# One change, three places: the norm's roots in a feed-forward layer, the mixes at a block end, and the tail of a recurrent layer

**Trace summary.** The page is one execution under the profiler, slowest core; times in us unless marked ns, Lnnn a source line. Parts: engine busy times, 40 slices in busy tenths (PEclk is TensorE's granted clock), DMA queues, the critical chain, the costliest instruction groups (busy, mean ns, idle before and its releaser), DMA issues.

```text
span 2265.3 us, 32795 instructions; the slowest of 8 cores (2248.6 to 2265.3 us)
## 1 busy us (share of the span) xinstructions
PE 1742.3 (77%) x10292; PEld 873.8 (39%) x10488; DVE 1138.3 (50%) x1722; ACT 919.1 (41%) x1671; POOL 406.0 (18%) x428
## 2 busy tenths in 40 slices
PE   4574657546777768898999995777675799898998
PEld 2232322213444444343444442444444344343443
DVE  6987868624666664323223212566667234343423
ACT  6777775634556662202021101565665221212120
POOL 2111101114232211010100004332220102020211
PEclk9786877668999998899999997899998899999999
DMA  9301111283444265420111044244436903021111
GB/s 187 68 19 65 57 47 47 82 199 69 109 94 105 69 138 126 86 84 29 66 46 42 34 103 100 57 104 103 99 76 131 188 8 103 28 91 41 61 33 56
DMA packets 82075, 183.98 MB, mean 81 GB/s; under 512 B 6130, under 2 KB 27122, under 8 KB 81908
## 3 DMA queue, kind: packets, MB, share of 16 engines
q0 software_dynamic: 38080, 59.87, 17.5%
q1 hardware_dynamic: 43828, 122.01, 15.9%
HBM read 195.58 MB, written 46.15 MB: 107 GB/s over the span
## 4 chain that ended last, share of the span: by engine, by line
PE 57%; DVE 15%; ACT 10%; issue 9%; DMA 6%; SPq 1%; POOL 1%; DVEq 1%; ACTq 0%; POOLq 0%
PE by_l L751 13%; PE bg_l L721 12%; PE ba_l L721 12%; PE psa_l L483 7%; DVE MX_l L1017 3%; DMA YL_l<-yb 3%; PE psa_l L535 2%; PE psa_l L557 2%; PE pr L389 2%; DVE SS_l L1003 2%; ACT PTB_l L1408 2%; PE psa_l L614 2%; PE psa_l L490 2%; PE po L404 1%; DVE BS L765 1%
## 5 line engine op out<-in xcount | busy, mean ns | idle before, releaser
L721 PE MATMUL bg_l<-HB_l,W1G_l 128*128 128x512 bf16 x1378 | 339.7, 387 | 51.6 <-DVE HACT_l L1153 49.8
L1153 DVE SCALAR_TENSOR_TENSOR HACT_l<-ba_l,SMW,GE_l 128x512 bf16<-128x512 f32 x176 | 132.1, 751 | 446.9 <-PE ba_l L721 384.3
L721 PE MATMUL ba_l<-HB_l,W1G_l 128*128 128x512 bf16 x1382 | 333.1, 381 | 1.4
L1481 ACT ACTIVATE GE_l<-bg_l,SMW 128x512 bf16<-128x512 f32 x176 | 121.0, 687 | 522.6 <-PE bg_l L721 520.7
L751 PE MATMUL by_l<-W2P_l,HACT_l 128*128 128x512 bf16 x1376 | 305.3, 379 | 1.7
L721 PEld LDWEIGHTS bg_l<-HB_l,W1G_l 128*128 128x128 bf16 x1408 | 139.0, 99 | 226.1 <-issue 68.7
L1396 ACT ACTIVATE PRB_l<-psa_l,MX_l 128x640 bf16<-128x640 f32 (+4 forms) x256 | 184.4, 724 | 70.8 <-DVE MX_l L1017 63.2
L1017 DVE TENSOR_REDUCE MX_l<-psa_l 128x2 f32<-128x1280 f32 (+4 forms) x128 | 169.3, 1322 | 77.2 <-PE psa_l L540 54.3
L721 PEld LDWEIGHTS ba_l<-HB_l,W1G_l 128*128 128x128 bf16 x1408 | 138.7, 99 | 169.5 <-issue 6.0
L751 PEld LDWEIGHTS by_l<-W2P_l,HACT_l 128*128 128x128 bf16 x1408 | 137.3, 98 | 163.3
L483 PE MATMUL psa_l<-WQKV_l,HQ_l 128*128 128x512 bf16 x720 | 190.7, 415 | 11.3 <-DVE HQ_l L963 4.9
(11 more groups left out here) (148 smaller groups left out, 2441.3 us busy)
## 6 DMA issues: line engine op xcount, KB each, us to landing
W1G_l<-w1i POOLq DMA_DIRECT2D x10, 2048.0 KB, 16.5
YR_l<-ya SPq DMA_DIRECT2D x32, 512.0 KB, 3.6
yb<-YR_l SPq DMA_DIRECT2D x32, 512.0 KB, 3.5
YL_l<-yb SPq DMA_DIRECT2D x64, 256.0 KB, 4.9
YS_l<-yb SPq DMA_DIRECT2D x32, 512.0 KB, 3.4
W2P_l<-w2p POOLq DMA_DIRECT2D x10, 1024.0 KB, 33.4
XB<-x SPq DMA_DIRECT2D x16, 512.0 KB, 4.4
ya<-Z SPq DMA_DIRECT2D x16, 512.0 KB, 2.8
```

What stands on the lines that cost most here:

```text
L721: i = pe.matmul(bank[:], R.W1G[j // 4][:, kc, s_ % 8 * 128: s_ % 8 * 128 + 128], R.HB[:, kc, :], start=(kc == 0), stop=(kc == CH - 1))
L1153: v.scalar_tensor_tensor(R.HACT[:, j, :], R.BA[jp][:], smw(f"b1i{l}")[:, 2 * j:2 * j + 1], R.GE[:, jp, :], ALU.add, ALU.mult).then_inc(dve ...
L1481: s.activation(R.GE[:, jp, :], R.BG[jp][:], AF.Gelu, bias=smw(f"b1i{l}")[:, 2 * j + 1:2 * j + 2]).then_inc(act_done.sem, act_done.tick("ge ...
```

**Starting point.**

| what | before |
|---|---|
| time, median of 3 | 2266.02 us (2265.45 to 2282.13) |
| profiled execution | 2266.85 us, span of its slowest core 2265.3 us |
| spans of the cores | 2248.6 to 2265.3 us |
| granted TensorE clock, mean by core | 0.908 to 0.917 |
| TensorE busy | 1742.3 us, 77% |
| VectorE busy | 1138.3 us, 50% |
| ScalarE busy | 919.1 us, 41% |
| GpSimd busy | 406.0 us, 18% |

**Computes.**

```python
# x: (8, 2048, 1024); each core takes one x[b]
def rwkv(x):                                   # recurrent layer
    x_prev = shift(x, 1)                       # previous token
    k, v, r = mix(x, x_prev, tmk) @ Wk.T, mix(x, x_prev, tmv) @ Wv.T, mix(x, x_prev, tmr) @ Wr.T
    wkv = scan(k, v, time_decay, time_first)   # running maximum, two running sums
    return (sigmoid(r) * wkv) @ Wo.T

def layer(x, l):                               # one attention + feed-forward layer
    h = shift_token(x)                         # upper half of the features one token back
    q, k, v = split(h @ wqkv[l])               # 8 heads of 64
    q, k = rotary_xpos(l2norm(q) * qs, l2norm(k) * ks)
    x = x + local_attention(q, k, v, window=512) @ wo[l]
    h = layernorm(shift_token(x)) * lg[l] + lb[l]
    a, g = split(h @ w1[l] + b1[l])            # 2 x 2730
    return x + (a * gelu(g)) @ w2[l] + b2[l]

x = x + layernorm(rwkv(layernorm(x)))
out = x + layernorm(layer(layer(layernorm(x), 0), 1))
```

**Change tried.** In the feed-forward layer the statistics of the next block's first two tiles come at pairs 13 and 15, their roots after the last GELU; the other two tiles follow in the second product; the transposes go behind tiles 0 and 2 of it instead of 0 and 1, and the scaled copy of the transposed norm is made by ScalarE (`hb_s`) instead of VectorE, for every block but the first. In the recurrent stage, ScalarE scales the mixes 1 and 2 of the next block ahead of `y0`. The tail (tiles 10 to 15) has loops of its own: PSUM places `PK` low, `PK` high and `PO` in turn, `z` and `x1` of tiles 12 to 15 in the memory of WR and WV, `x1` on VectorE, statistics one tile ahead, six semaphores for each kind of store. The attention weights are loaded from the last step on, and the first transposes of the attention come ahead of the last output product.

```diff
@@ PSUM places and buffers
-            return PK[:, 0:1024] if g in (13, 15) else PO[:, 0:1024]
+            if g in (10, 13):
+                return PK[:, 0:1024]
+            if g in (11, 14):
+                return PK[:, 1024:2048]
+            return PO[:, 0:1024]
+        def zb(g):
+            if g < 12:
+                return Z[:, g % 2, :]
+            return WR[:, 2 * (g - 12):2 * (g - 12) + 2, :].rearrange("p c o -> p (c o)").bitcast(F32)
+        def x1b(g):
+            return X1T[:, g % 2, :] if g < 12 else WV[:, 4 + g - 12, :]
+        def xres(g):
+            return XB[:, g % 2, :] if g < 14 else XA[:, g % 2, :]
@@ def out_pe
-            elif g == 13:
-                pe.wait_ge(dve_done.sem, dve_done.at("dd", NPS - 2))
+            elif g in (10, 11):
+                pe.wait_ge(dve_done.sem, dve_done.at("dd", NPS + g - 12))
             else:
-                pe.wait_ge(dve_done.sem, dve_done.at("z", g - 2 if g > 13 else g - 1, 1))
+                pe.wait_ge(dve_done.sem, dve_done.at("z", g - 3 if g > 11 else g - 1, 1))
@@ def rwkv_pe
+                if ps == NPS + 4:
+                    pe.wait_ge(act_done.sem, act_done.at("rg", NPS - 1, 1))
+                    hq_pe(pe, 0, 0)
+                    hq_pe(pe, 0, 1)
                 if 0 <= ps - 5 < NT:
                     out_pe(pe, ps - 5)
@@ def rwkv_v
-            for ps in range(NPS + 6):
+            for ps in range(NPS):
...
+            wkv_v(v, NPS - 1)
+            ln2_v(v, 10)
+            for g in range(10, NT):
+                if g + 1 < NT:
+                    ln2_v(v, g + 1)
+                else:
+                    hq_v(v, 0, 0)
+                    hq_v(v, 0, 1)
+                z_v(v, g)
+                x1_v(v, g)
@@ def rwkv_s
                 if last:
+                    sc_s(s, 1, ps // 4 + 1)
+                    sc_s(s, 2, ps // 4 + 1)
                     if 0 <= g < NT:
                         y0_s(s, g)
-                    sc_s(s, 1, ps // 4 + 1)
-                    sc_s(s, 2, ps // 4 + 1)
+            for g in range(10, NT + 1):
+                if g < NT:
+                    rstd1_s(s, MV2[:, g % 4, :], dve_done.at("m2", g), "r2", g)
+                if g > 10:
+                    y0_s(s, g - 1)
@@ def front_g
+                if ps == NPS - 1:
+                    g.wait_ge(pe_done.sem, pe_done.at("v", NPS - 1, 1))
+                    g.wait_ge(dve_done.sem, dve_done.at("mix", 2, NF - 1))
+                    wa_g(g, 0)
+                    qz_g(g, 0)
...
+            g.wait_ge(dve_done.sem, dve_done.at("aa", NPS - 1, 1))
+            for n in range(3):
+                yt_g(g, 0, n)
+            for q in range(10, NT + 1):
+                if q == NT - 2:
+                    rt_g(g, 0, 0)
+                if q < NT:
+                    negmean_g(g, MV2[:, q % 4, :], act_done.at("r2", q), "n2", q)
+                    nz_g(g, q)
+                if q > 10:
+                    n3_g(g, q - 1)
+            yt_g(g, 0, 3)
@@ def ffn_pe
-                    if tc < 2 and fb + 1 < NF:
-                        zt_pe(pe, l, fb + 1, tc)
+                    if tc in (0, 2) and fb + 1 < NF:
+                        zt_pe(pe, l, fb + 1, tc // 2)
@@ def ffn_v
-                    if fb + 1 < NF and j in (7, 15):
-                        zs_v(v, l, fb + 1, j // 8)
-                    if fb + 1 < NF and j in (9, 17):
-                        zn_v(v, l, fb + 1, j // 8 - 1)
+                    if fb + 1 < NF and j in (13, 15):
+                        zs_v(v, l, fb + 1, 0, (j // 2 - 6,))
+                if fb + 1 < NF:
+                    zn_v(v, l, fb + 1, 0)
...
-                    if tc < 2 and fb + 1 < NF:
-                        hb_v(v, l, fb + 1, tc)
+                    if fb + 1 < NF:
+                        if tc == 0:
+                            zs_v(v, l, fb + 1, 1)
+                        elif tc == 1:
+                            zn_v(v, l, fb + 1, 1)
@@ def hb_s, def ffn_s
+        def hb_s(s, l, fb, p):
+            R = F[l]
+            for half in range(2):
+                s.wait_ge(pe_done.sem, pe_done.at("zt", l, fb, p, half))
+                for cc in range(4):
+                    c = half * 4 + cc
+                    s.activation(R.HB[:, c, p * 256:p * 256 + 256],
+                                 tp(l, fb, p, half)[:, cc * 256:cc * 256 + 256],
+                                 AF.Identity, scale=smw(f"lng{l}")[:, c:c + 1],
+                                 bias=smw(f"lnb{l}")[:, c:c + 1]
+                                 ).then_inc(act_done.sem, act_done.tick("hb", l, fb, p, half))
-                    if fb + 1 < NF and j in (7, 15):
-                        p = j // 8
-                        rstd_s(s, R, 0, 2, dve_done.at("zv", l, fb + 1, 2 * p + 1),
-                               "zr", l, fb + 1, p)
-                for tc in range(4 if l == 1 else 0):
+                if fb + 1 < NF:
+                    rstd_s(s, R, 0, 2, dve_done.at("zv", l, fb + 1, 1), "zr", l, fb + 1, 0)
+                for tc in range(4):
                     n = 4 * fb + tc
-                    rstd_s(s, R, 2 + n % 2, 1, dve_done.at("fv", n), "fr", n)
+                    if l == 1:
+                        rstd_s(s, R, 2 + n % 2, 1, dve_done.at("fv", n), "fr", n)
+                    if fb + 1 < NF:
+                        if tc == 0:
+                            hb_s(s, l, fb + 1, 0)
+                            rstd_s(s, R, 0, 2, dve_done.at("zv", l, fb + 1, 3), "zr", l, fb + 1, 1)
+                        elif tc == 2:
+                            hb_s(s, l, fb + 1, 1)
```

More of the change, by code:

```diff
@@ L157, in build @@
         xz_in = [sem(f"xz{k}_in") for k in range(2)]
-        x1_out = [sem(f"x1_{k}_out") for k in range(2)]
-        y0_out = [sem(f"y0_{k}_out") for k in range(2)]
+        x1_out = [sem(f"x1_{k}_out") for k in range(6)]
+        y0_out = [sem(f"y0_{k}_out") for k in range(6)]
         wa_in = [sem(f"wa{l}_in") for l in range(2)]
@@ L226, in build @@
         MV1 = fsb("MV1", [128, NT, 4], F32)
-        MV2 = fsb("MV2", [128, 2, 4], F32)
-        MV3 = fsb("MV3", [128, 2, 4], F32)
+        MV2 = fsb("MV2", [128, 4, 4], F32)
+        MV3 = fsb("MV3", [128, 4, 4], F32)
         ZJ = fsb("ZJ", [128, D], BF16)
@@ L236, in __init__ @@
             def __init__(self, l):
+                self.l = l
                 pa = ExitStack()
@@ L347, in po, with y0_landed, x1_landed, x1_made @@
         def po(g):
-            return PK[:, 0:1024] if g in (13, 15) else PO[:, 0:1024]
+            if g in (10, 13):
[6 more added lines that the diff above has]
+                return Z[:, g % 2, :]
+            return WR[:, 2 * (g - 12):2 * (g - 12) + 2, :].rearrange(
+                "p c o -> p (c o)").bitcast(F32)
+        def x1b(g):
+            return X1T[:, g % 2, :] if g < 12 else WV[:, 4 + g - 12, :]
+        def xres(g):
+            return XB[:, g % 2, :] if g < 14 else XA[:, g % 2, :]
+        def y0_landed(e, g):
+            e.wait_ge(y0_out[g % 6], 16 * (g // 6 + 1))
+        def x1_landed(e, g):
+            e.wait_ge(x1_out[g % 6], 16 * (g // 6 + 1))
+        def x1_made(e, g):
+            if g < 10:
+                e.wait_ge(act_done.sem, act_done.at("x1", g))
+            else:
+                e.wait_ge(dve_done.sem, dve_done.at("x1", g))
         def rot(n):
@@ L620, in attn_pe @@
             R = A[l]
[L621 to L630, removed]
             pe.wait_ge(wa_in[l], 16)
             for n in range(l, 2):
+                if l == 0:
+                    pe.wait_ge(dve_done.sem, dve_done.at("z", NT - 2, 1))
                 for w in range(3):
                     qkv_pe(pe, l, n, w)
+                if l == 0 and n == 0:
+                    pe.wait_ge(dve_done.sem, dve_done.at("z", NT - 1, 1))
+                    hq_pe(pe, 0, 2)
             pe.wait_ge(pool_done.sem, pool_done.at("qn", l, 0))
@@ L693, in zt_pe @@
                 elif fb > 1 or p:
-                    pe.wait_ge(dve_done.sem,
-                               dve_done.at("hb", l, fb if p else fb - 1, 1 - p, half))
+                    pe.wait_ge(act_done.sem,
+                               act_done.at("hb", l, fb if p else fb - 1, 1 - p, half))
                 for tt in range(2):
@@ L707, in ffn_pe @@
             for fb in range(NF):
-                pe.wait_ge(dve_done.sem, dve_done.at("hb", l, fb, 1, 1))
+                if fb:
+                    pe.wait_ge(act_done.sem, act_done.at("hb", l, fb, 1, 1))
+                else:
+                    pe.wait_ge(dve_done.sem, dve_done.at("hb", l, 0, 1, 1))
                 for j in range(NJ):
@@ L791, in z_v, with x1_v @@
                 hs = slice(512 * h, 512 * h + 512)
-                v.scalar_tensor_tensor(Z[:, g % 2, hs], po(g)[:, hs], MV2[:, g % 2, 2:3],
-                                       XB[:, g % 2, hs], ALU.mult, ALU.add
+                v.scalar_tensor_tensor(zb(g)[:, hs], po(g)[:, hs], MV2[:, g % 4, 2:3],
```

(62 more changed lines are left out.)

67 lines of the change are left out of this document (36 added, 31 removed).

**Effect.** Faster: a run takes 5.0% less time than it did.

The kernel after the change took 2157.6 us (median of 4 runs, 2156.18 to 2158.27), the kernel before 2274.07 us (2265.45 to 2344.7) beside it; the ratio of the two is 0.9499, 95% interval 0.9449 to 0.9549. Some executions, of either kernel, have a lower granted clock on the cores of a die and take longer (here, by its time, the one of 2344.7 us), and ratios and comparisons leave them out. Both traces shown are of core 2, the slowest core of both: span 2265.3 us before, 2156.7 us after, 108.6 us less.

The account below looks back on a forecast made before the run. The prediction took TensorE to bound the feed-forward layers and a chain through VectorE and ScalarE the recurrent layer. Savings of 36 + 14 + 35 = 85 us gave 2181 us, range 2158 to 2212.

Parts of the forecast that it names:

- The feed-forward term: Feed-forward layers: 12 TensorE pauses of 3.05 us at block ends, behind ScalarE's roots, all go; 36.6 us saved.
- The block ends: Recurrent layer: scaling ahead of the output tile's norm saves some 7 us at each of two block ends, 14 us.
- The tail: Last state product to first QKV product: 67 us falls to some 32 us, a saving of 35.
- The forecast's step that failed: Tail: three PSUM places and own buffers take out the waits for earlier tiles, including 23.30 us for a store.
- The rival forecast: Second feed-forward product: ScalarE's copies and roots hold TensorE some 8 us twice at six ends, 96 us; 2312 us; slower 0.03.

**Why the prediction was right, and where its sizes were not.**

The forecast was 2181 us by three savings, 36 + 14 + 35 = 85 us; the kernel took 2157.6 us, 108 less than the 2266.02 us it started from, 0.4 us under the low end of the range of 2158 to 2212. The direction holds, and so do the mechanisms of the three savings, that of the tail in part; that it came so near the end of the range, and not nearer the forecast, is one term much too small, one too large, and some 10 us of clock that no term had. The main cause of the measured outcome is the first: the roots of the next block's norm, taken in the first product, held the GELU and with it TensorE. With statistics and roots put back there, their loads with them, and all else as after, the kernel took 63 us more on cores 0 to 3, of the 103 us that the change saves on them (2254 to 2151.5 us, medians of these cores).

**The feed-forward term, forecast 36.6 us, is 62 us.** This is the mis-sized term. The forecast took the 3.05 us pause of one block of layer 0 for all twelve. Two were not like it: in the first block of each layer the pauses were 7.66 and 11.58 us, because ScalarE works in the order of its program, the root stood there for statistics of tiles whose loads were late, and the loads went beside the second product's weights. That is 4.61 + 8.53 = 13.1 us more. Another 14.8 us are matmuls that ran slower behind pauses (eight in 3.14 to 3.57 us instead of 1.89 behind five of the twelve, fewer behind two more; the granted clock was 0.58 from 918 to 925 us, behind one of them, so mostly at the lower of its two levels, 1.2 and 2.4 GHz), which the forecast had left out. These make 64.5 us in the first products; 2.8 us were lost again behind the last second product of layer 0. The page of before had the pauses in one line, 49.8 us of idle time ended by VectorE's product, and the forecast did not read it: 12 x 3.05 makes only 36.6.

What makes a pause was shown by taking the table loads away: with the roots in the first product, but computed as Identity (so that the norm's scale is no root), the 3.05 us pauses fell to 0.50 us, by the two loads of 1.28 us, and the kernel took 38 of the 63 us less on cores 0 to 3 (42 of 62 in the feed-forward stages). The rest is the wait for statistics, for which ScalarE stood 5.79 us at a 0.50 us pause; the loads of the tiles were back there too, so they carry no more than these 20 us. The Trainium skill states ("ScalarE: Activation LUTs", What ACT_TABLE_LOAD costs) about 1283 ns for such a load, the same for every set; the trace agrees, 1.28 us at each. The section adds a drain and comes to about 2.66 us for every switch; here the activation starts 1.30 us after the load does (1800.08 to 1801.38 us), and the measured number decides. The page's Rules for kernel authors ask to do all of one set before switching. In a block of layer 0 the change goes that way, and moves what is left: there were two round trips in the first product, and there is one now in the second, where ScalarE had been idle.

**The block ends, forecast 14 us, gave 14.3 us where they are and 11 at the end.** The two block ends with an output tile got shorter by 7.05 and 7.26 us on the slowest core. With the output tile put back ahead of the scaling, the last state product ended 13.4 to 15.3 us later on cores 0 to 3 and the kernel took 11 us more on them; on the slowest core 4 us of the gain go to the tail, which waits for transfers either way.

**The tail, forecast 35 us, gave 27.7 us** from the last state product to the first QKV product (66.1 to 38.4 us). The forecast's step that failed is that the waiting would go with the places and buffers. One 23.3 us wait for a store went, and a wait of 20.5 us from issue to landing for a tile of `x` came, behind the same weight load, now started 20 us ahead of the last state product; 13.5 us of it held VectorE. By parts (median of eight cores): all output products of the tail in one PSUM place made it 14 us longer, the weights started late 5 us, sums and X1 in two buffers 3 us. The last two are small because another transfer is awaited at the same time, not because they are free: with the weights late TensorE stood 22.5 us for them, with two buffers VectorE stood 18.0 us for a store. 14 + 5 + 3 do not make 27.7; two parts undone together were not run, nor were X1 on VectorE and the attention's first transposes ahead of the last output product put back.

**The rest, 24.2 - 14.3 = 9.9 us ahead of the tail on the slowest core, is the clock of that execution and not the order of the work.** Its steps in the last block took 23.9 us before and 21.4 to 22.4 us after. Before, the clock was granted at 0.81 in such a stretch, and 16 matmuls of a gemm took 4.38 us; after, 1.00 and 3.62 us. But cores 4 and 5 of the kernel before have no such stretch: 16 matmuls took 3.62 us and the steps 20.9 to 22.4 us there, and the last state product ended at 426.3 and 430.9 us, some 15 us behind the 412.0 to 415.7 us of the kernel after, which is what the block ends make. The timelines of core 2 before, core 4 before, core 2 after, and core 0 of the kernel after with its weights loaded late:

```profile
383.19 4.38 PE L389 MATMUL pk<-XK,WK 128*128 128x512 bf16 x16
```
```profile
376.45 3.62 PE L389 MATMUL pk<-XK,WK 128*128 128x512 bf16 x16
```
```profile
385.91 3.62 PE L418 MATMUL pk<-XK,WK 128*128 128x512 bf16 x16
```
```profile
395.28 4.38 PE L418 MATMUL pk<-XK,WK 128*128 128x512 bf16 x16
```

The slower gemm appears with the change in place as well, on some cores of some executions; in the profile of the kernel after it is on none of the eight, in that of the kernel before on six. Whether the change makes it rarer stays open. The forecast had no term for it, so these 10 us of the 108 came by luck.

**The rival forecast**, that ScalarE's copies and roots hold TensorE in the second product for 96 us, did not come: the eight copies took 3.74 us in a product whose tile takes 9.5 us, and TensorE shows no idle row there.

The terms close: on cores 0 to 3, 63 + 11 + 27.7 (the last from the slowest core's trace) = 101.7, beside 103 us measured, 2254 to 2151.5. On the slowest core alone, 62.0 + 14.3 + 27.7 + 9.9 = 113.9, less 5.3 us by which the two attention stages came out longer, is its 108.6.

**What to carry to other kernels.**

A small operation that needs other tables costs an engine that works in program order two loads (2 x 1.28 us here) and whatever its input is late by (up to 14.31 us), and everything behind it in the program pays; put it where the engine's consumers have slack, not where its input happens to be ready. Size a repeated pause from the summed idle time of its group, not from one instance: the odd instances were two and a half and nearly four times as long here. Compare stages before whole times when the clock differs between cores. And a load that is pulled ahead takes its time from the transfers beside it: look which of them is awaited first.

**What the runs showed of the hardware.**

- A pause of 3.05 us was followed by eight matmuls in 3.14 to 3.43 us in some cases, and in 1.89 us in others; behind pauses of 0.50 us in the same places they took 1.89 us.
- The granted clock had a value between the two levels: 0.81 on core 2 of the kernel before between 384 and 398 us, in the recurrent stage, where 16 matmuls took 4.38 us; and 1.00 in the feed-forward products after. The Trainium skill ("TensorE: Matmul & The Clock Gate", Seeing it yourself) tells of such a state, 13/16, for three or more cores of a die in dense matmuls, and advises to budget it for sustained all-core dense work; in the profiled execution of the kernel after, the densest stretches (76.0 us of first products, 0.37 us idle each by the mean on core 2) ran at 0.98 to 1.00 on all eight cores in layer 0, so the state did not come with them there. In the kernel before it came on six cores, 83 to 103 us in all, between 296 and 541 us: in the recurrent stage, its tail and the first attention.
- A 512 KB load of `x` beside 4 MB of weights took 20.5 us to land; over the kernel before the median of these was 4.4 us.
